# Layer 1: close of the last unit with fewer sums ahead of its denominators and products on GpSimd; last latents ahead of the turn of the shifts

**Profile.** The page is one execution under the profiler, slowest core; times in us unless marked ns, Lnnn a source line. Parts: engine busy times, 40 slices in busy tenths (PEclk is TensorE's granted clock), DMA queues, the critical chain, the costliest instruction groups (busy, mean ns, idle before and its releaser), DMA issues. The chain is left out here.

```text
span 313.1 us, 5110 instructions; the slowest of 8 cores (308.1 to 313.1 us)
## 1 busy us (share of the span) xinstructions
PE 294.5 (94%) x1820; PEld 235.3 (75%) x1820; DVE 181.7 (58%) x388; ACT 115.1 (37%) x281; POOL 97.7 (31%) x124
## 2 busy tenths in 40 slices
PE   8988899999999978999889999999999999899994
PEld 7766799999999957878457566666655555799993
DVE  2277556213443166899959867997944956364201
ACT  2385732211111153433346554445435451422100
POOL 1000000095444132644506654654644000000370
PEclk9999999999999999999959999999999999999998
DMA  3789669699999029700000000000000000260500
GB/s 99 229 268 324 238 208 351 163 296 272 297 361 309 9 53 317 276 2 1 0 0 2 0 0 2 1 0 2 1 1 2 0 0 2 38 264 4 209 2 26
DMA packets 19433, 36.26 MB, mean 116 GB/s; under 512 B 6582, under 2 KB 11280, under 8 KB 19152
## 3 DMA queue, kind: packets, MB, share of 16 engines
q1 hardware_dynamic: 19408, 35.93, 36.3%
HBM read 35.67 MB, written 0.24 MB: 115 GB/s over the span
## 5 line engine op out<-in xcount | busy, mean ns | idle before, releaser
L872 POOL TENSOR_TENSOR m_hidden<-m_hidden,m_wide 128x200 f32<-128x200 f32 x48 | 32.1, 696 | 100.2 <-DMA m_wide<-route 82.3
L1407 DVE TENSOR_REDUCE a_nmax<-psum 128x1 f32<-128x482 f32 (+3 forms) x78 | 48.5, 649 | 11.8 <-PE psum L1217 11.6
L840 PE MATMUL psum<-xnT,w_expert 128*128 128x200 f32 x288 | 51.7, 334 | 0.0
L1357 ACT ACTIVATE wa<-psum 128x400 f32<-128x400 f32 (+1 forms) x76 | 36.0, 503 | 37.9 <-PE psum L1250 35.2
L840 PEld LDWEIGHTS psum<-xnT,w_expert 128*128 128x128 f32 x288 | 48.8, 190 | 0.7 <-issue 0.6
L866 DVE TENSOR_TENSOR m_hidden<-m_sg,psum 128x200 f32<-128x200 f32 x52 | 18.8, 362 | 52.5 <-ACT m_sg L861 52.2
L861 ACT ACTIVATE m_sg<-psum 128x200 f32<-128x200 f32 x52 | 17.3, 337 | 69.4 <-PE psum L840 69.4
L1249 PE MATMUL psum<-a_qA,a_kHH 128*128 128x400 f32 (+1 forms) x96 | 36.0, 375 | 0.5 <-DMA a_qH<-a_by_tile 0.5
L1424 POOL TENSOR_TENSOR a_acc<-a_acc,wa 128x400 f32<-128x400 f32 (+1 forms) x23 | 30.2, 1311 | 17.9 <-ACT wa L1357 15.5
L1217 PE MATMUL psum<-a_kHH,a_qA 128*128 128x482 f32 (+3 forms) x78 | 33.1, 432 | 2.0 <-DVE a_nmax L1407 2.0
L1250 PE MATMUL psum<-a_qH,a_kL 65*128 65x400 f32 (+1 forms) x96 | 33.3, 347 | 0.0
(11 more groups left out here) (166 smaller groups left out, 390.7 us busy)
## 6 DMA issues: line engine op xcount, KB each, us to landing
w_expert<-in_experts SPq DMA_DIRECT2D x36, 384.0 KB, 10.0
m_w_expert<-in_experts SPq DMA_DIRECT2D x16, 384.0 KB, 7.4
m_wide<-route SPq DMA_DIRECT2D x6, 800.0 KB, 7.1
wvo<-in_wvo SPq DMA_DIRECT2D x1, 2560.0 KB, 18.2
a_wqk<-in_wqk SPq DMA_DIRECT2D x4, 512.0 KB, 9.6
a_wr<-in_wr SPq DMA_DIRECT2D x1, 1024.0 KB, 12.5
wa<-in_wqk SPq DMA_DIRECT2D x1, 960.0 KB, 20.1
rk_rope<-in_rope_k SPq DMA_DIRECT2D x1, 768.0 KB, 10.1
```

Source lines behind the costliest of these rows:

```text
L840: last = nc.tensor.matmul(P[:, s, half * T:(half + 1) * T], w[n % RING][:, c:c + FF], k.xnT[:, kt, :], start=(kt == 0), stop=(kt == KT - 1))
L872: nc.gpsimd.tensor_tensor(hidden[m % HIDDEN][:], hidden[m % HIDDEN][:], wide[:, e, :], ALU.mult).then_inc(weighed, 1)
L1357: nc.scalar.activation(pt[j % PT][0:m, s % 2, :], slot_tile(s), ACT.Exp).then_inc(exped, 1)
L1407: nc.vector.tensor_reduce(of_part(nmax, i), part_tile(i), AX.X, ALU.max, negate=True).then_inc(part_max, 1)
```

**Starting point.**

| what | value |
|---|---|
| time, median of 3 runs | 314.43 us (313.99 to 315.1) |
| profiled execution, its own time | 314.92 us |
| its span, slowest core (core 1) | 313.1 us |
| spans of the 8 cores | 308.1 to 313.1 us |
| TensorE busy | 294.5 us, 94% |
| VectorE busy | 181.7 us, 58% |
| ScalarE busy | 115.1 us, 37% |
| GpSimd busy | 97.7 us, 31% |

**Reference program.**

```python
q_hk = (hidden_q @ Wq.T).reshape(Bv, Sv, H, K)              # 16 heads of 128
q_big = jnp.einsum('bshk,hkq->bshq', q_hk, w_kc_q)          # 192 wide
q_big = _apply_rope(q_big, sin_q, cos_q)
kv_r = _apply_rope(kv_c, sin_k[None], cos_k[None])          # the keys, 64 wide
q_r = jnp.einsum('bshq,hqr->bhsr', q_big, W_qr)
k_r = jnp.einsum('bld,hdr->bhlr', kv_r, W_kr)
scores = jnp.einsum('bhsr,bhlr->bhsl', q_r, k_r)
attn = jax.nn.softmax(scores, axis=-1)
ctx_c = jnp.einsum('bhsl,bld->bhsd', attn, kv_r)
ctx_lat = jnp.einsum('bhsd,hkd->bhsk', ctx_c, w_kc_kv)
return ctx_lat.transpose(0, 2, 1, 3).reshape(Bv, Sv, H * K) @ Wo.T
...
x = x + jnp.tanh(g_xattn[1]) * attention(_layernorm(x), ctx_512, ...)
x = x + jnp.tanh(g_ffn[1]) * experts(_layernorm(x), ...)
```

**Change tried.** In the approach, the latents of the last pair (with their casts and subtraction) stand ahead of the turn of the first shifts. In the close of the last unit, the denominators take the sums without the last key tile and add that tile by two more products with ones; the last tiles' products with the keys stand at other places, the very last behind the denominators. ScalarE copies the finished key products out of PSUM, and GpSimd multiplies them with the reciprocals. The blank products between the last projections are left out, and 5 instead of 4 stand ahead of them.

```diff
-    between = {0: [("vo", 2)], 1: [("turn_shift", 0), ("keep_shift", 0)], 2: [("latent", 7)], 3: [("vo", 3)], 4: [("awake", 2)]}
+    between = {0: [("vo", 2)], 1: [("latent", 7), ("turn_shift", 0), ("keep_shift", 0)], 3: [("vo", 3)], 4: [("awake", 2)]}
...
-    for j in range(NSLOT // 2):
+    for j in range(NSLOT // 2 - 1):
         by_slot[2 * j + 2].append(("sum", j))
+    kv_after = {s: range((s - 1 - BATCH) // 2, (s - 1) // 2) for s in range(BATCH + 1, NSLOT - BATCH + 2, BATCH)}
+    kv_after |= {NSLOT - 3: range(NSLOT // 2 - 4, NSLOT // 2 - 2), NSLOT: (NSLOT // 2 - 2,)}
...
-            if last or n == CHUNKS - 1:
+            if not last and n == CHUNKS - 1:
                 by_slot[at].append(("keep", u * CHUNKS + n))
...
         def total_of(pe, u):
-            pe.wait_ge(summed, (NKT - 1) * (u + 1))
+            last_unit = u == UNITS - 1
+            pe.wait_ge(summed, (NKT - 1) * (u + 1) - last_unit)
...
             for up in range(2):
-                last = nc.tensor.matmul(P[64 * up:64 * up + 64, ring_bank["den", u], 0:CH], ones[:], acc[u % 2][:, up, :], start=True, stop=True)
+                last = nc.tensor.matmul(P[64 * up:64 * up + 64, ring_bank["den", u], 0:CH], ones[:], acc[u % 2][:, up, :], start=True, stop=not last_unit)
+            if last_unit:
+                pe.wait_ge(exped, NSLOT)
+                for up in range(2):
+                    last = nc.tensor.matmul(P[64 * up:64 * up + 64, ring_bank["den", u], 0:CH], ones[0:KREST, :],
+                                            pt[(NSLOT // 2 - 1) % PT][0:KREST, up, :], start=False, stop=True)
             last.then_inc(den_done, 1)
+            if last_unit:
+                times_kv(pe, NSLOT // 2 - 1)
...
-                if u == UNITS - 1 and h % 4 < 3:
-                    k.keep_awake(AWAKE_BANK, 1)
...
-                        k.keep_awake(AWAKE_BANK, 4)
+                        k.keep_awake(AWAKE_BANK, 5)
...
-                if s % BATCH == 1 and BATCH < s < NSLOT + BATCH:
-                    for j in range((s - 1 - BATCH) // 2, (s - 1) // 2):
-                        times_kv(pe, j)
+                for j in kv_after.get(s, ()):
+                    times_kv(pe, j)
...
+            act.wait_ge(pair, NSLOT // 2)
+            nc.scalar.copy(acc[0][:, 0, :], P[:, 6 + (UNITS - 1) % 2, 0:CH]).then_inc(kv_copied, 1)
             next_norm.scalar_std(act)
...
+            pool.wait_ge(kv_copied, 1)
+            pool.wait_ge(cc_ready, UNITS - 1)
+            for n in range(CHUNKS):
+                pool.wait_ge(inverted, CHUNKS * (UNITS - 1) + n + 1)
+                cols = slice(n * SQ, (n + 1) * SQ)
+                nc.gpsimd.tensor_tensor(cc[NB - 1][:, 1, cols], acc[0][:, 0, cols], rden[:, cols], ALU.mult).then_inc(cc_ready, 1)
```

More of the change, by code:

```diff
@@ L1073, in layer_1 @@
         summed, summed_p, den_done, inverted, kept_ones = (sem(n) for n in ("summed", "summed_p", "den", "inverted", "kept_ones"))
-        scored, exped, pair, cc_ready, proj, added = (sem(n) for n in ("scored", "exped", "pair", "cc_ready", "proj", "added"))
+        scored, exped, pair, cc_ready, proj, added, kv_copied = (
+            sem(n) for n in ("scored", "exped", "pair", "cc_ready", "proj", "added", "kv_copied"))
         norm, normed = layer_norm(k, 2, st, bank0=6)
```

**Effect.** Change in run time: -0.81%.

The kernel became faster: 312.43 us against 314.9 us, medians of 11 runs each, and the ratio is 0.9919 with a 95% interval of 0.9896 to 0.9942, so 1.8 to 3.3 us. The forecast was 311.0 us in a range of 309.6 to 313.2.

The account below looks back on a forecast made before the run. TensorE was taken to bound both places in layer 1, so gains reach the end: 314.4 - 2.6 (approach) - 0.8 (close) = 311.0 us, range 309.6 to 313.2.

Parts of the forecast that it names:

- The last latents can run before the shifts are there: Approach to layer 1's scores: GpSimd's last sums for the latents ended at 156.08, a microsecond before, so latents fill TensorE's 1.15 us gap.
- 2.6 us from the approach, the clock held as the likelier case: Before the scores: filled gap about 0.9 us, latents and composition about 1.8 us less, score parts perhaps 0.5; 2.6 us taken.
- If the clock falls all the same, 1.2 us stay: Approach to the scores: should the granted clock still fall with the latents moved ahead, 1.2 us of gain would remain.
- ScalarE keeps the shift 0.8 us later, and that is hidden: Before the first score: ScalarE keeps the shift behind the last casts, perhaps 0.8 us later, hidden by work still ahead.
- The first reciprocal comes 0.4 us earlier, by key products moved into a gap of TensorE and one put behind the denominators: Close of layer 1: two key products fill a TensorE gap, the last follows the denominators; first reciprocal 0.4 us earlier, 260.6.
- 0.7 to 0.9 us from the close: Close of layer 1: reciprocals back to back end at 263.7, last GpSimd product by 264.3 instead of 265.01; 0.7 to 0.9 us.
- Without the blank products between the last projections the clock may fall in the close: Rival: clock falls there and through the layer norm, later shift delays the first score; near 315.5 us, slower 0.06.

**Why the prediction was right, and where it was off.**

**The main cause is TensorE's clock ahead of the scores.** Three stretches are timed on every core: the approach, from the third of the four value compositions to the first exponential; the close, from the last unit's first reciprocal to the router's first product; and layer 1, from that composition to that product. In the kernel before TensorE stood idle for 1.15 us until the minimum of the shifts was there, and on seven of the eight cores of the profile the granted clock fell behind this wait, on the slowest core to 0.50 for the whole stretch from 158 to 162 us, which is the lower of its two levels, 1.2 GHz. The products behind it took nearly twice as long on that core: 1.60 instead of 0.90 us for the last latents, 1.98 instead of 1.08 us for the last value composition. With the latents in the wait the clock stayed at 1.00 in the approach on all eight cores of the profile. The Trainium skill, TensorE: Matmul & The Clock Gate, section "What's actually happening", states that TensorE's default state is the slow clock and that activity releases it. The trace agrees in the main: 1.00 on all eight cores where the wait was filled, a fall on seven of eight where it was not; the eighth kept its clock with the same wait.

That the clock is the cause and not a companion was shown by six blank products (their results are not read) in that wait, with all useful work left in its old order: layer 1 fell from 114.63 us in the mean to 113.02 us, 113.00 to 113.06 over the cores, and the time to 0.9953 of before (0.9933 to 0.9974). The latents moved into the wait, and nothing else changed, gave 112.35 us and 0.9938 (0.9907 to 0.997). So of 2.28 us, 1.61 are the clock and 0.67 the useful work that left its old place; the intervals of the two times overlap, so that split rests on the traces. The whole change but with denominators that wait for all sums, as before, took 111.49 us on the seven cores that kept their clock, so the close with products on GpSimd takes a further 0.87 us off (8.87 to 8.00 us in the close itself); the fewer sums put 0.13 us on, to 111.62 us.

Point by point:

- *The last latents can run before the shifts are there.* Right. In the kernel before GpSimd's last sums for them ended a microsecond ahead of the turn, and in the new kernel the latents end at 159.86 us and the turn starts at 159.95.
- *2.6 us from the approach, the clock held as the likelier case.* The mechanism was right, the size came from one core. On the core that it was read from, the slowest, the approach was 10.15 us, so the kernel after is 2.83 us shorter; the mean over the cores was 9.44 us, and 2.12 us were gained. The latents and the last composition got 0.70 + 0.90 = 1.60 us shorter on that core's figures, where half of their time, 1.8 us, had been put.
- *If the clock falls all the same, 1.2 us stay.* Not shown. The case was seen once, on one core of the kernel that kept the full sums: the approach took 8.23 us, 1.2 us under the mean of before. But its latents still ran at full clock. On the two cores of before of which that also holds the approach took 8.89 and 9.08 us, so 0.7 to 0.9 us stayed.
- *ScalarE keeps the shift 0.8 us later, and that is hidden.* It came 0.9 us later (3.96 us behind the third composition instead of about 3.1), and the first score did wait 0.29 us for the shift's transfer. That cost nothing: ScalarE's table load for the exponential ended later than the first score.
- *The first reciprocal comes 0.4 us earlier, by key products moved into a gap of TensorE and one put behind the denominators.* This step failed. It came 0.1 us later. What the forecast took for a gap were short waits for the exponentials, 0.19 to 0.34 us each, some of which stayed; and the two products with ones that were added take as long as the key product of a tile, 0.89 us. With all sums waited for and the old order, the first reciprocal stands 6.45 us behind the first scores of the last six slots, 6.57 us in the whole change.
- *0.7 to 0.9 us from the close.* That the number fits is luck. The close itself became 0.87 us shorter, but the fewer sums took 0.13 us back ahead of it, so this half of the change gave 0.73 us (112.35 to 111.62), with other terms than forecast: nothing from the denominators, all from reciprocals and products that no longer take turns on VectorE. From the first reciprocal to the end of the last product 4.03 us became 3.17. The four reciprocals took 2.69 us, not 4 x 0.78 = 3.12, and a GpSimd product of 100 columns 0.40 us, not up to 0.59. ScalarE first copies the key products out of PSUM for GpSimd, in 0.49 us; the copy ends before the second reciprocal does and delays only the first products. The Trainium skill, PSUM — Partial Sum Buffer, section "The four PSUM rules", states that GpSimd cannot touch PSUM. No run here shows that.
- *Without the blank products between the last projections the clock may fall in the close.* It did not: 1.00 from 262 to 270 us on all eight cores, and the close took 8.00 to 8.01 us on each.

The forecast was 3.4 us, the time gained 2.5 us, layer 1 3.0 us in the mean. The difference to the 3.0 us is the core that the approach was read from (2.6 against 2.28 us) and the denominators. That the time gained less than the mean core is within the interval (1.8 to 3.3 us) and was not followed further: in both profiles the slowest core is the one that came latest from the layers before. In the new kernel's that was core 4, where TensorE had waited 3.68 us for GpSimd in the experts of layer 0.

**What to carry to other kernels.**

Where TensorE waits for a short chain on another engine, look at the granted clock behind the wait on every core, and price the wait with what the slower clock does to the next products: here that was 1.61 us in the mean, more than the wait of 1.15 us itself. Useful work that is ready belongs into the wait, and where there is none, blank products hold the clock too: they brought 1.61 of the 2.28 us. Before reordering products to have an operand ready earlier, see whether the engine waits for that operand: here the denominators started 0.75 us after the last sums were there, and fewer sums gained nothing.

**What the runs showed of the hardware.**

The same program with the same wait kept its clock on one core and lost it on seven in one execution. Where it was lost, the products slowed at different distances behind the wait: on two cores the turn of the shifts already took 0.38 instead of 0.28 us, on three the latents were the first (1.17 to 1.60 us instead of 0.90), and on two only the composition behind them (1.97 us instead of 1.08).

With the latents moved, none of eight cores lost the clock in three profiles and one in a fourth, where the close differed but nothing ahead of the scores did; with the blanks none did in two profiles. With the wait left empty 14 of 16 cores lost it, in two profiles. Where it held, layer 1 agreed to 0.15 us over all cores of a profile.

In three profiles the last experts ran at a granted clock of 0.81 on some cores while the others stayed at 1.00: on cores 2 to 5 in two of them, on cores 2 and 3 in the third. So it was no whole die (cores 0 to 3, 4 to 7) that slowed. Those cores took 45.8 to 46.7 us from the router's first product to VectorE's last instruction, instead of 39.97.

Reciprocals of 128 x 100 with a product behind each followed each other every 0.98 to 1.00 us. Four in a row took 2.69 us, 0.67 us each, with GpSimd's products running beside them.
